# Slots from two digits, a radial network ahead of the scatter, and a first logits pass beside the reload

## The edit

`prepare`, `count_edges`, `place_edges`, `scatter_records` and `load_sorted` are gone. One block, `front`, stands for the first four. Each destination id is split into a block (`>> 7`) and a place in it (`& 127`). TensorE turns the one-hot marks of the places with an identity and counts with them (5 columns a matmul); a running sum gives the first slot for each place and block, stored as two digits in bf16; 80 small matmuls look the digits up for all edges. The rank of an edge among those of its own column is one pass over 125 edges. The radial network runs in `front` on the edges in given order, 8 columns at a time in 10 groups, and its 64 outputs go into the record, which grows from 25 to 80 numbers. All slots of columns 0 to 39 are ready at once, then those of columns 40 to 79; the scatter of a group of 8 columns also waits for that group's radial outputs. The 80 records of each column are scattered straight from `small`.

`logits_l0` now begins with the reload of the records, makes `ohT` on ScalarE in six parts, turns the radial outputs into `h3d` with transposes, makes the penalties inside turn 4, adds the edge attributes for 16 tiles at a time, and is unrolled. The factors of layer 3 move to the feed-forward stage.

```diff
+def front(e, i):
...
+        @block.gpsimd
...
+            g.wait_ge(prefilled, 16 * 4)
+            for c in range(EC):
+                if c % HC == 0:
+                    g.wait_ge(slotted, c // HC + 1)
+                if c % GC == 0:
+                    g.wait_ge(acted[3], c // GC + 1)
+                if c >= 16:
+                    g.wait_ge(written[c % 16], 16 * (c // 16))
+                g.indirect_dma_start(e.rec[:, :], bass.IndirectOffsetOnAxis(ap=e.slotI[:, c:c + 1], axis=0),
+                                     e.small[:, c, :], None).then_inc(written[c % 16], 16)
...
+        @block.sync
+            sp.dma_start(e.dsts[:, :], i["dst"].rearrange("(p c) -> p c", c=EC)).then_inc(dst_in, 16)
...
+            sp.dma_start(e.dstrow[0:EP, :], line(i["dst"]).to_broadcast([EP, EDGES])).then_inc(row_in, 16)
+            for k in range(4):
+                sp.dma_start(e.rec.rearrange("(p j) f -> p (j f)", p=P)[:, k * SEG // 4 * RW:(k + 1) * SEG // 4 * RW],
+                             e.phantom).then_inc(prefilled, 16)
...
+            sp.wait_ge(ranked, EC)
+            sp.dma_start(e.Wqkv, rows(i["L0_gnn_Wqkv"])).then_inc(e.Wqkv_in, 16)
...
+        @block.vector
...
+            for q in range(G):
+                if q >= 2:
+                    v.wait_ge(counted, q - 1)
+                v.tensor_tensor(e.ohlo[:, q % 2, :, :], e.lane[0:EP, None, :].to_broadcast([EP, GC, P]),
+                                e.digf[:, 1, q * GC:(q + 1) * GC, None].to_broadcast([EP, GC, P]),
+                                ALU.is_equal).then_inc(marked, 1)
+            v.wait_ge(x_in, 32)
+            ln_vector(v, e, ln0, e.x)
+            v.wait_ge(counted, G)
+            for h in range(NB):
+                v.tensor_tensor_scan(e.before[:, h, :], e.zeros[:, 0:EC], counts[:, h, :], 0.0, ALU.add, ALU.add).then_inc(totals, 1)
...
+            def ranks(first, last):
...
+                    v.scalar_tensor_tensor(out=e.junkw[:, c % 4, :], in0=e.dstrow[0:EP, :].rearrange("p (a c) -> p c a", c=EC)[:, c, :],
+                                           scalar=e.dstf[:, c:c + 1], in1=e.lower[0:EP, 0:EP], op0=ALU.is_equal, op1=ALU.mult,
+                                           accum_out=e.rank[:, c:c + 1]).then_inc(ranked, 1)
...
+            ranks(0, HC)
+            slots(0)
+            ranks(HC, EC)
+            slots(1)
...
-            def turn(it, half, k):
...
-                for j in range(SC):
...
-                    v.scalar_tensor_tensor(out=e.junk[0:EP, j % (SC // 2), :], in0=e.nodeno[0:EP, :],
...
-                hold(v, (rank, it * (2 * SC) + 2 * SC), (kept, it - 1), *[(sem, k * 16) for sem in written[half]])
-                v.tensor_tensor(e.slotbuf[:, half, :], e.slota[:, :], e.slotb[:, :], ALU.add).then_inc(slots, 1)
...
@@ logits_l0
...
+        @block.sync
+            sp.dma_start(e.srt[:, :, :], e.rec[:, 0:RS].rearrange("(t p) f -> p t f", p=P)).then_inc(rec_in, 16)
+            sp.dma_start(e.hunits[:, :, :], e.rec[:, RS:RW].rearrange("(t p) f -> p t f", p=P)).then_inc(units_in, 16)
+            sp.wait_ge(lcopied, 1)
+            sp.dma_start(e.dlocd[:, :], e.dlocT[0:NT, :]).then_inc(dkept, 16)
...
+            spread(0)
...
+        @block.scalar
...
+            for c in range(6):
+                a.wait_ge(back[c % 2], 16 * (c // 2 + 1))
+                if c:
+                    a.wait_ge(marked, c)
+                a.activation(e.away[:, :], e.spread[:, c % 2, :], ACT.Abs, bias=e.laneN[:, 0:1]).then_inc(absed, 1)
+                a.wait_ge(absed, c + 1)
+                a.activation(e.ohT[:, c * C:(c + 1) * C], e.away[:, :], ACT.Relu, scale=-1.0, bias=e.ones[:, 0:1]).then_inc(marked, 1)
...
-                layers = mlp.tensor(pe, it, peeled)
-                blks = node_blocks(e, (it + 1) * U, U) if more else None
...
@@ feed-forward stage of layer 0, vector
+            for k in range(8):
+                st(v.scalar_tensor_tensor(out=e.fack, in0=e.srt[:, :, F_TYPE:F_TYPE + 1].to_broadcast([P, NT, 8]),
...
-        e.rec = table("rec", SLOTS, RS)
+        e.rec = table("rec", SLOTS, RW)
```

More of the change, by code:

```diff
@@ L26 @@
 RT = RING // U
-SC = 8
+GC = 8
+AHEAD = 16
 PAIRS = RING // 2
@@ L31 @@
 PAD_NODE = NODES
-F_SRC, F_DST, F_W, F_TYPE, F_A4, F_A8, F_A8N, F_ID = 0, 1, 2, 3, 4, 8, 16, 24
-RS = 25
+F_SRC, F_DST, F_W, F_TYPE, F_A4, F_SUM = 0, 1, 2, 3, 4, 8
+RS, HU = 16, 64
+RW = RS + HU
+SILU_2MOM = 1.679177
 SEG = SLOTS // P
@@ L51, in hold @@
         eng.nop(nofuse=True)
[L54 to L71, removed]
 class Steps:
@@ L282, in _ @@
-            steps(v.memset(e.zerosb[:, :], 0.0))
+            steps(v.memset(e.phantom, 0.0))
             steps.settle()
[L284 to L292, removed]
@@ L308, in count_edges @@
[L308 to L346, removed]
@@ L348, in place_edges @@
[L348 to L361, removed]
+            v.memset(e.phantom.rearrange("p (j f) -> p j f", f=RW)[:, :, F_DST:F_DST + 1], float(PAD_NODE)).then_inc(blank_ready, 1)
@@ new lines, in slots @@
+            def slots(k):
+                part = slice(k * HC, (k + 1) * HC)
+                v.wait_ge(looked, k + 1)
+                steps(v.tensor_tensor(e.sel[:, :, :, :], found[k], e.ohhi[:, part, None, :].to_broadcast([EP, HC, 2, NB]), ALU.mult))
+                steps.settle()
+                steps(v.tensor_reduce(e.picked[:, :, :], e.sel[:, :, :, :], AX.X, ALU.add))
+                steps.settle()
+                steps(v.scalar_tensor_tensor(out=e.slotf[:, :], in0=e.picked[:, :, 0], scalar=float(P), in1=e.picked[:, :, 1],
+                                             op0=ALU.mult, op1=ALU.add))
+                steps.settle()
+                v.wait_ge(ranked, (k + 1) * HC)
+                v.tensor_tensor(e.slotI[:, part], e.slotf[:, :], e.rank[:, part], ALU.add).then_inc(slotted, 1)
@@ L476, in scatter_records @@
-def scatter_records(e, nodes):
-    nc = e.nc
-    rank, slots, staged, kept = e.sem("rank"), e.sem("rec_slots"), e.sem("rec_staged"), e.sem("rec_kept")
-    written = [e.landed() + e.landed() for half in range(2)]
-    with nc.Block() as block:
-        def column_turns(eng, body):
-            for half in range(2):
-                body(half, half, 0)
-            with eng.Fori(1, EC // SC // 2) as k:
-                for half in range(2):
-                    body(k * 2 + half, half, k)
+            v.tensor_copy(e.blki[:, :], e.blk[:, :]).then_inc(blocks, 1)
@@ new lines, in _ @@
+            for b in range(NB):
+                v.wait_ge(qtaken, 3 * b + 2)
+                for k in range(3):
+                    left = e.tk_[:, b, :] if k == 0 else e.rest[:, b, :]
+                    steps(v.tensor_copy(e.tk3[:, b, k, :], left))
+                    steps.settle()
+                    if k < 2:
+                        steps(v.tensor_tensor(e.rest[:, b, :], left, e.tk3[:, b, k, :], ALU.subtract))
+                        steps.settle()
+            v.wait_ge(blocks, 1)
@@ new lines, in _, with turn @@
+            for k in range(4, AHEAD):
+                radial_on_tensor(pe, k)
+            def turn(b):
+                pe.wait_ge(ln1.normed, b + 1)
+                if b >= 2:
+                    pe.wait_ge(hcopied, b - 1)
+                for c in range(4):
+                    ins = pe.transpose(e.ps[2 + b % 2][:, c * P:(c + 1) * P], e.t0[:, b, c * P:(c + 1) * P], e.ident[:, :])
+                ins.then_inc(hturned, 1)
+            turn(0)
+            pe.wait_ge(e.Wqkv_in, 32)
+            for b in range(NB):
+                if b + 1 < NB:
+                    turn(b + 1)
+                pe.wait_ge(hcopied, b + 1)
+                for n in range(3):
+                    m = 3 * b + n
+                    if m >= BANKS:
+                        pe.wait_ge(qtaken, m - BANKS + 1)
+                    ps = e.ps[4 + m % BANKS]
+                    for k in range(4):
+                        pe.matmul(ps[:, :], e.hT[:, k, b * P:(b + 1) * P], e.Wqkv[:, k, n * D:(n + 1) * D],
+                                  start=(k == 0), stop=False)
+                        if k == 1 and AHEAD + 2 * m < 4 * G:
+                            radial_on_tensor(pe, AHEAD + 2 * m)
+                    pe.matmul(ps[:, :], e.ones[0:1, :], e.bqkv[0:1, n * D:(n + 1) * D], start=False,
+                              stop=True).then_inc(qsummed, 1)
+                    if AHEAD + 2 * m + 1 < 4 * G:
+                        radial_on_tensor(pe, AHEAD + 2 * m + 1)
@@ new lines, in _, with turn @@
+            ln_scalar(a, e, ln0, e.x, e.h, ACT.Relu)
+            for k in range(4, AHEAD):
+                radial_on_scalar(a, k)
+            a.wait_ge(prefilled, 16 * 4)
+            ln_scalar(a, e, ln1, e.h, e.t0, ACT.Identity)
+            a.wait_ge(e.cols_in, 16 * 2)
+            def turn(b):
+                a.wait_ge(hturned, b + 1)
+                for c in range(4):
+                    ins = a.activation(e.hT[:, c, b * P:(b + 1) * P], e.ps[2 + b % 2][:, c * P:(c + 1) * P], ACT.Identity,
```

(193 more changed lines are left out.)

759 lines of the change are left out of this document (338 added, 421 removed).

## What the kernel has to compute

```python
h = relu(layernorm(x))
# layer 0: attention over the edges
q, k, v = split(layer_norm(h, ln1_g, ln1_b) @ Wqkv + bqkv)       # 625 x 512 each
a = einsum('ehd,ehd->eh', q[src] * D**-0.5, k[dst]) + edge_attr_8 + edge_attr_8_n2
e = exp(a - segment_max(a, dst)[dst])                            # 8 heads
agg = segment_sum(v[src] * (e / segment_sum(e, dst)[dst]), dst)
...
# layer 1: radial network on each edge, before its messages
u = edge_attr_8
for W in (W_mlp1, W_mlp2, W_mlp3):                               # 8x64, 64x64, 64x64
    u = 1.679177 * silu(u @ W / sqrt(W.shape[0]))
tpw = u @ W_mlp4 / sqrt(64)
...
# layer 3: each logit is scaled by (1 + et_emb[edge_type]) * edge_weight
```

## Baseline

| what | value |
|---|---|
| time, median of 3 runs | 2397.96 us (2393.77 to 3070.84) |
| profiled execution, its own time | 2395.71 us |
| its span | 2394.0 us |
| TensorE (PE) busy | 1870.4 us, 78% |
| VectorE (DVE) busy | 1429.3 us, 60% |
| ScalarE (ACT) busy | 773.1 us, 32% |
| GpSimd (POOL) busy | 841.1 us, 35% |

### Profiler output for the unedited kernel

How to read it: one execution, slowest core, us unless ns; L and a number is a source line. 1 busy time by engine, 2 the same in 40 slices (tenths; PEclk the granted TensorE clock), 3 DMA queues, 4 the chain that set the end, 5 groups by cost and what they waited for, 6 DMA issues and landing times. The chain is left out here.

```text
span 2394.0 us, 31772 instructions
## 1 busy us (share of the span) xinstructions
PE 1870.4 (78%) x7112; PEld 1112.3 (46%) x7125; DVE 1429.3 (60%) x3335; ACT 773.1 (32%) x1826; POOL 841.1 (35%) x855
## 2 busy tenths in 40 slices
PE   4590049959699799996859999999999578864593
PEld 2230013324345444444427888888888434434241
DVE  4865467647310266784237777777777468245575
ACT  0220014400211100463037777777777300210000
POOL 0188245257100174660014444454544100000372
PEclk9795579969899899998969999999999879885597
DMA  2111366357591274663224444444443266012373
GB/s 57 58 43 12 58 183 188 106 167 210 181 370 11 76 230 140 201 199 112 86 91 134 136 148 135 150 136 140 144 146 125 97 199 202 1 48 105 100 210 100
DMA packets 158585, 313.53 MB, mean 131 GB/s; under 512 B 48527, under 2 KB 69906, under 8 KB 157863
## 3 DMA queue, kind: packets, MB, share of 16 engines
q0 software_dynamic: 62704, 195.37, 27.4%
q1 hardware_dynamic: 93694, 114.72, 14.9%
q10 hardware_dynamic: 2105, 2.43, 0.4%
HBM read 250.74 MB, written 61.62 MB: 130 GB/s over the span
## 5 line engine op out<-in xcount | busy, mean ns | idle before, releaser
L755 POOL DMA_INDIRECT gb<-d_ts,srcI x168 | 160.9, 958 | 312.5 <-ACTq L1294 219.0
L1084 PE MATMUL psum<-gb,oh 128*128 128x512 f32 x504 | 258.7, 653 | 3.0 <-DVE gb L1054 2.5
L1626 ACT ACTIVATE units<-psum,bkvc,gkvc 128x128 f32<-128x128 f32 x632 | 228.5, 471 | 1.1 <-PE psum L1584 1.1
L755 POOL DMA_INDIRECT gb<-d_th,srcI x84 | 82.5, 982 | 383.5 <-POOLq L1706 346.9
L1398 PE MATMUL psum<-msgs,marks 128*128 128x512 f32 x336 | 167.5, 623 | 3.7 <-DVE msgs L1359 2.7
L1531 POOL DMA_INDIRECT d_lgd<-lg,oslot x79 | 79.4, 1005 | 254.6 <-DVE lg L1682 250.1
L1081 PE MATMUL psum<-wparts,oh 128*128 128x16 f32 (+1 forms) x252 | 137.7, 546 | 13.5 <-DVE oh L1053 10.7
L1527 POOL DMA_INDIRECT gkv<-d_tkv,osrc x79 | 76.7, 970 | 194.0 <-POOLq L1469 161.8
L1315 ACT ACTIVATE msgs<-t,srt 128x128 f32<-128x128 f32 x252 | 78.2, 389 | 201.4 <-DVE t L1343 190.5
L1618 ACT ACTIVATE hid<-hid,nb,rs 128x512 f32<-128x512 f32 x158 | 120.3, 809 | 49.6 <-DVE nb L1661 49.6
L1591 PE MATMUL psum<-kW2h,hTh 128*128 128x512 f32 x316 | 131.9, 417 | 0.6 <-issue 0.6
(11 more groups left out here) (361 smaller groups left out, 4108.8 us busy)
## 6 DMA issues: line engine op xcount, KB each, us to landing
d_vd<-zeros SPq DMA_DIRECT2D x7, 3072.0 KB
gb<-d_vd SPq DMA_DIRECT2D x21, 1024.0 KB, 5.5
W<-in_L_gnn_W SPq DMA_DIRECT2D x2, 4096.0 KB, 18.4
spread<-d_dlocd SPq DMA_DIRECT2D x6, 896.0 KB, 4.9
h3r<-d_h3d SPq DMA_DIRECT2D x84, 64.0 KB, 3.4
seg<-d_slod SPq DMA_DIRECT2D x7, 768.0 KB, 4.3
ea<-in_edge_attr SPq DMA_DIRECT2D x78, 64.0 KB, 1.7
Wqkv<-in_L_gnn_Wqkv SPq DMA_DIRECT2D x1, 3072.0 KB
```

The source lines that it names most:

```text
L755: g.indirect_dma_start(buf[:, t % ring, :], None, table[:, :], bass.IndirectOffsetOnAxis(ap=index[:, t:t + 1], axis=0)).then_inc(got[t % r ...
L1084: pe.matmul(e.acc[:, bass.ds(blk * D, D)], e.oh[:, t % U, :].bitcast(F32), e.gb2[:, t % U, :], start=False, stop=True, skip_group_check=Tr ...
L1626: i = a.activation(e.units[:, (4 * k + c) * P:(4 * k + c + 1) * P], e.ps[3 + k][:, c * P:(c + 1) * P], ACT.Relu, scale=e.gkvc[:, 4 * k + c ...
```

## Forecast, written ahead of the run

The first 486 us were taken as a row of stages each waiting for the one before; gains of 54 + 18 + 32 + 33 + 8 = 145 us, a little taken off for radial groups, gave 2260 us, range 2230 to 2300.

## Timing with the edit

Change in run time: -4.1%.

The changed kernel takes 2297.95 us (median of 4 runs, 2294.47 to 2302.11) against 2397.65 us before: a ratio of 0.959 with a 95% interval of [0.9567, 0.9613], about 100 us less. Before's highest run, 3070.84 us, is not in the ratio. The forecast was 2260 us with a range of 2230 to 2300, so the direction was right and the size 38 us too large.

A forecast was written before the change was run, and what follows sets the result against it.

The forecast's parts named there:

- The start of the scatter: Front before the first record: marks 12 us, layer norm and placing 15, rank passes 16, loads near 50; 54 us earlier.
- The scatter: First to last record: 80 issues of 1.42 us, without staging copies and slots between them, take 130 us; 18 less.
- From the last record to the first product: Reload to first product, 67 us before: factors and most one-hot work leave, 35 us left for it; 32 less.
- The turns: First logits loop, 21 turns: without the radial layers on TensorE, 5.3 us a turn and not 6.85; 33 us less.
- the wait behind them: After the 21 turns, before the softmax: the drain of the radial network goes, about 8 us less.
- The factors: They leave the reload piece (17 us) and hide under the feed-forward matmuls.
- The other side: Records, destination row and strided reloads crowd DMA engines; scatter and loop gain nothing, front starts late: 2370 us; slower 0.01.

## Looking back

### Why the prediction was right in direction and 38 us off in size

**The main cause of the gain.** The first 486 us of the kernel are stages that wait for each other, and what they lost in time moved the end. The softmax of layer 0 began at 390.0 us instead of 490.6, and the median fell from 2397.65 to 2297.95 us. The largest part is the first logits pass without the radial layers. With these layers taken out of the old kernel alone, its 21 turns went from 143.9 to 122.2 us, the wait behind them from 20.4 to 10.5 us, and the time from 2397.8 to 2366.1 us. In the changed kernel the radial network runs ahead of and beside the scatter of the records, and no issue of the scatter but the first waited longer than 0.31 us. The rest of the gain is 27.0 us in the scatter, 20.7 us between its last record and the first query-key product, some 17 us in the turns and the wait behind them that the radial layers do not account for, and 4.0 us ahead of the scatter.

**How near the forecast came.** It was 2260 us with a range of 2230 to 2300, and 2297.95 us lies 2 us inside that range. This is in part luck: the start of the scatter came 50 us later than forecast and the first product lost another 11 us, while the scatter, the turns and the wait behind them gained 17 us more than forecast. With these three as forecast the time would have been outside the range.

**The start of the scatter (forecast: 54 us earlier; measured: 4.0).** This is the step that failed. The forecast put the work ahead of the first record at about 43 us and the loads at about 50 us, let the two overlap, and had the first record leave near 57 us. From the end of ScalarE's issues at 61.9 us to the first record at 108.4 are 46.5 us, near the forecast's 43. What failed is above all the overlap: most of the work stands behind the loads and not beside them. The loads were longer too. The last of the small loads was in at 70.7 us and its field in the records at 73.2, 16 us later than 57; GpSimd then stood another 35.2 us for the slots. With the destination row broadcast to 128 partitions and not to 125 the same sum is 39.3 + 47.1 = 86.4. Two things put work and loads in line.

- The load of the destination row goes to 125 partitions, and its busy share is that of about five of the 16 DMA engines. With the row and the fill of the record table issued behind the small loads, the row was alone from 50 to 62 us and showed a share of 0.33 at 131 GB/s. Broadcast to 128 partitions instead, with nothing else changed in the kernel, the loads ran at a share of 0.98 and 378 GB/s. The first record left 22 us earlier, and the kernel took 2277.1 us and not 2297.95. The Trainium skill has the rule on its page "DMA: Bandwidth & Descriptors", in the section "Why a DMA increments its semaphore by 16 and not by 1": a load issued from SyncE or ScalarE uses the largest number of engines up to 16 that divides the slowest dimension of both its sides, which for 125 is 5. The trace agrees, with 0.33 against 5/16 = 0.31.
- ScalarE issues its five small loads ahead of its first evacuation (the copy of a TensorE result out of PSUM, for which TensorE and VectorE wait), and three issues of 39 KB held it for 19.0, 28.7 and 9.0 us, since the row and the fill of the record table lay ahead in the DMA engines. With this bulk issued behind them the five ended at 17.2 us and the kernel took 2271.2 us in one run. With the five handed to SyncE, ScalarE's first evacuation moved from 63.2 to 10.0 us, but the kernel took 2282.7 us, only 15 us less, because VectorE then waited until 64.6 us for the node features.

**The scatter (forecast: 18 us shorter; measured: 27.0).** The mechanism was right and the term too small. The issues took 1.20 us and not 1.42, so 80 of them with 0.30 us between made 120 us, where the forecast took 130. The radial outputs, for which a group of eight columns waits, held nothing up: every wait between two issues is 0.3 us. Why an issue became shorter is not shown by a run of its own; before, VectorE was in its long slot passes during the scatter, and the two longest issues, of 2.9 and 2.6 us, lay beside its passes over 2,560 columns.

**From the last record to the first product (forecast: 32 us shorter; measured: 20.7).** The factors and most of the one-hot table did leave this piece. What was mis-sized is the cost of the second reload, of the radial outputs, for which the forecast had left 35 us for the whole piece where it took 46.1. That reload stands ahead of the source rows in SyncE's queue, and a store of 42 KB behind it held that queue for 13.9 us. With it issued last and its transposes moved from turn 7 to turn 10 the first product came 26 us after the first reload was issued and not 40, and the kernel took 2284.2 us. With the reload moved alone, TensorE stood 12.6 us for it at its first transpose, VectorE lost 10.0 us in the turns, and the kernel took 2294.65 us.

**The turns (forecast: 33 us shorter; measured: 34.8) and the wait behind them (forecast: 8; measured: 14.1).** The size was right, at 5.19 us a turn where 5.3 was forecast. The reason was right only in part: the forecast gave the whole gain to the radial layers, and their removal alone from the old kernel gave 21.6 us. VectorE's own work in a turn was put at 4 x 0.64 + 2.3 us; the row of the products has 0.69, which makes 5.0 and changes nothing in the forecast's "about 5".

**The factors.** They were forecast to hide under the feed-forward matmuls, and they do: VectorE makes them and then still stands 113 us for TensorE, where it stood 129 us before.

**The other side (forecast as the strongest way: DMA engines so crowded that nothing is gained, 2370 us).** The crowding was real at the start, where the row to 128 partitions won back 21 us and the bulk behind the small loads 27 us. Both in one kernel were not run, so how near the first record comes to 57 us stays open. The later stages it left alone: the turns moved 236 GB/s and took 5.19 us each.

### What to carry to other kernels

When two costs lie ahead of an event, ask whether they may overlap before taking the larger one: an engine that issues loads ahead of its own work is in both sums. Look at the partition count of a large load and at its busy share of the DMA engines; here a share near 5/16, at a third of the rate that the other shape reached, told that the shape and not the bytes was the limit. When a late load is moved back in a queue, see whether its first reader has to move back in its engine's order too: here that was worth 10 us.

### What the runs showed of the hardware

- Three loads of 39 KB held ScalarE, which issued them, for 19.0, 28.7 and 9.0 us with bulk in the DMA engines; the same three issues took 7.2, 2.0 and 2.5 us without it. The bulk was issued by SyncE, and ScalarE paid. SyncE was held too, in a load of 2 KB behind its own bulk for 36.8 us.
- A broadcast of 4.9 MB to 125 partitions took 40 us, and where it was alone its busy share was about a third of the DMA engines. To 128 partitions it landed 19.6 us after its issue, beside the rest of the bulk, at 378 GB/s in all.
- With the small loads on SyncE, the node features (1.3 MB, issued from 1.85 us, some 6 us ahead of the bulk) were in only at 64.6 us. Being issued first did not make them land first. With the bulk issued behind the small loads VectorE took them up at 31.3 us without a wait, so it was the bulk that made them late; how it got ahead of them was not taken apart.
